# One maximum over three PSUM banks in the cross-attention of a two-layer decoder

## The chip, the cores and the metric

The kernel runs on one core of one Trainium2 chip. The metric is the device time of one execution in microseconds. The parts of a core are TensorE (PE, with its weight loads shown apart as PEld), VectorE (DVE), ScalarE (ACT), GpSimd (POOL) and SyncE (SP), which issues the DMAs. They run side by side, each through its own list of instructions in order, and wait for one another by semaphores.

## The reference

Two decoder layers over 32 sequences of 56 tokens with 128 features; each step is followed by a residual sum and a layer norm. The steps are self-attention, cross-attention over 1,500 context rows for each sequence, and a mixture of experts; then the same three kinds again in other variants. The change touches the two cross-attentions. What one of them computes, with 16 heads of 8 features:

```
q = (x @ Wq + bq).reshape(B, 56, 16, 8)
k = (ctx @ Wk + bk).reshape(B, 1500, 16, 8)
v = (ctx @ Wv + bv).reshape(B, 1500, 16, 8)
scores = einsum('bhqd,bhkd->bhqk', q, k) * scale      # layer 1: masked keys are -inf
out = einsum('bhqk,bhkd->bhqd', softmax(scores), v)
return out.reshape(B, 56, 128) @ Wo + bo
```

The softmax needs the maximum of each query's 1,500 scores, or a number near it.

## The kernel before, in words

The kernel is one program of twelve stages, one behind the other; `cross_attention` is called twice, once for each layer.

A cross-attention goes through 32 sequences in 16 turns of two, and each sequence through 8 pairs of heads. One pair of one sequence is a **unit**, so there are 256 units in each of the two calls. The queries of a pair are 2 x 56 = 112 columns. The 1,500 keys are three parts of 500, one for each of three PSUM banks.

For each unit the scores are computed twice. The first time queries lie on partitions and keys on columns (`bank[k][0:112, 0:500]`, L597, banks 0 to 2), and only their maximum is taken: VectorE reduces each bank to one column of `mx3` (L702), and a small reduction over the three columns gives the negated maximum `nmx` (L708). `shift_matmul` (L570) turns this column into a row, which it writes to partition 96 of bank 2, and `shift_copy` (L695) copies the row into the stack of queries. The second time keys lie on partitions (`scores_matmul`, L554, banks 3 to 5); the row then subtracts the maximum within the matmul itself, and ScalarE takes the exponential (L649) into `probs`. `pv_matmul` (L563) multiplies these by the values and collects in bank 6; `pv_copy` (L654) takes them out. The second computation runs two units behind the first (`LAG = 2`).

Bank 7 (`MISC`) serves the spare jobs, one in each slot: the keys of a sequence two ahead (`keys_matmul`, L538, in the slots of pairs 2, 3 and 4), the values of the next sequence (`values_matmul`, L544, pairs 5, 6 and 7) and the sums of a sequence done (`sum_matmul`, L576, pair 1). The slot of pair 0 has none. In the first turn there are no sums, in the last no keys, and in its second sequence no values. ScalarE copies the keys to `kf` (L637); VectorE rounds them (`key_round`, L691), GpSimd splits the rest into three bf16 parts (`split_keys`, L716 to L721), and SP's DMAs stack the parts (`stack_keys`, L743).

The order on each engine is written out by hand, in `tensor_slot`, `scalar_slot`, `vector_slot` and `gpsimd_slot`. TensorE's order in the slot of unit u is: maximum matmul into bank 0; scores 0 of unit u-2; probabilities x values, part 1, of unit u-3; shift matmul of unit u-1; maximum matmul into bank 1; scores 1; probabilities x values, part 2; maximum matmul into bank 2; scores 2; the spare job; probabilities x values, part 0, of unit u-2. The waits ahead of the maximum matmuls are these:

```
if not (first and w == 0):
    e.wait_ge(S["bank_max"], (u - 1) * KBANKS + k + 1)
    if k == SHIFT:
        e.wait_ge(S["shift_row"], u)
```

`bank_max` counts the reductions of single banks, `unit_max` the small reductions, `shift_row` the copies of the row. `SHIFT` is 2. VectorE's order in a slot is: reduction of bank 0, `shift_copy` of the unit before, reduction of bank 1, `key_round` where there is one, reduction of bank 2, small reduction.

Of the kernel before, what the change touches and what calls it, by code (L numbers as in the profile page):

```python
# [29 lines left out]
F32 = mybir.dt.float32  # L30
# [2 lines left out]
ACT = mybir.ActivationFunctionType  # L33
ALU = mybir.AluOpType
AX = mybir.AxisListType.X

SEQS, SEQ, D = 32, 56, 128
HEADS, HD = 16, 8
# [9 lines left out]
PAIRS = HEADS // 2  # L48
# [3 lines left out]
KB = 500  # L52
KBANKS = KEYS // KB
# [424 lines left out]

def cross_attention(nc, bank, name, W, qx_dram, mask_rows, at_dram, den_dram, consts, I):

# [11 lines left out]
    UT = 2 * PAIRS  # L496
    TURNS = SEQS // 2
    LAG = 2
    SUM_AT, K_AT, V_AT = 1, (2, 3, 4), (5, 6, 7)
    SCORES, PV, MISC = 3, 6, 7  # L500
    Q = 2 * SEQ
    SHIFT = KBANKS - 1
    with Stage(nc, name) as g:
        wk, wv, bk = g.sb("wk", [D, D]), g.sb("wv", [D, D]), g.sb("bk", [D, 1])
        ctx = [g.sb(f"ctx{i}", [D, KEYS]) for i in range(2)]
# [3 lines left out]
        qs = [g.sb(f"qstack{i}", [STACK, PAIRS, Q], BF16) for i in range(2)]  # L509
        vs = [g.sb(f"v{i}", [CH, CHUNKS, PAIRS, 2 * PR]) for i in range(2)]  # L510
        pt = [g.sb(f"probs{i}", [CH, CB, Q]) for i in range(KBANKS)]
        mx3 = [g.sb(f"mx3_{i}", [Q, KBANKS]) for i in range(2)]
        nmx = [g.sb(f"nmx{i}", [Q, 1], BF16) for i in range(2)]
        pv = [g.sb(f"pv{i}", [D, PAIRS, 2, SEQ]) for i in range(2)]
        att = g.sb("att", [48, PAIRS * SEQ])
        identb, sumq = consts["identb"], consts["sumq"]
        S = {n: g.sem(n) for n in (
            "weights_loaded", "rows_loaded", "ones_set", "ctx_loaded0", "ctx_loaded1", "k_ps", "k_f32", "k_rounded", "v_ps",
            "v_copied", "q_loaded0", "q_loaded1", "max_ps", "bank_max", "unit_max", "shift_ps", "shift_row",
            "score_ps", "probs", "pv_ps", "pv_copied", "sum_ps", "summed", "bias_loaded_sums_stored")}  # L520
        k_stacked = [[g.sem(f"k_stacked{i}_half{j}") for j in range(2)] for i in range(2)]
        P = Steps(g.sem("split_steps"), " ".join(f"rest{n} m{n} l{n} hh{n}" for n in range(KBANKS)))
# [57 lines left out]
        def tensor_slot(e, i, w, first, last):  # L580

            b, j = w // PAIRS, w % PAIRS
            seq, u = i * 2 + b, i * UT + w
            lb, lj, lu = (w - LAG) % UT // PAIRS, (w - LAG) % PAIRS, u - LAG
            pb, pj, pu = (w - LAG - 1) % UT // PAIRS, (w - LAG - 1) % PAIRS, lu - 1
            more = not (last and b == 1)
            for k in range(KBANKS):
                if k == 0:
                    if j % (PAIRS // 2) == 0:
                        e.wait_ge(k_stacked[b][j // (PAIRS // 2)], (i + 1) * KDMA)  # L590
                    if j == 0:
                        e.wait_ge(S[f"q_loaded{b}"], (i + 1) * QDMA)
                if not (first and w == 0):
                    e.wait_ge(S["bank_max"], (u - 1) * KBANKS + k + 1)
                    if k == SHIFT:
                        e.wait_ge(S["shift_row"], u)
                e.matmul(bank[k][0:Q, 0:KB], qs[b][:, j, :], ks[b][:, j, k * KB:(k + 1) * KB],  # L597
                         start=True, stop=True).then_inc(S["max_ps"], 1)
                if not (first and w < LAG):
                    scores_matmul(e, lu, lb, lj, k, first and w == LAG)  # L600
                if k < 2 and not (first and w < LAG + 1):
                    pv_matmul(e, pu, pb, pj, k + 1, first and w == LAG + 1)
                if k == 0 and not (first and w == 0):
                    shift_matmul(e, u - 1, (j - 1) % 2)
            if not (first and w == 0):
                spare_read(e, seq, b, j, first, last)
            if j in K_AT and not last:
                if j == K_AT[0]:
                    e.wait_ge(S[f"ctx_loaded{b}"], (i + 2) * 16)
                keys_matmul(e, b, K_AT.index(j))  # L610
            if j in V_AT and more:
                values_matmul(e, 1 - b, V_AT.index(j))
            if j == SUM_AT and not first:
                e.wait_ge(S["pv_copied"], (seq - 1) * PAIRS)
                sum_matmul(e, b)
            if not (first and w < LAG):
                if lj == 0:
                    e.wait_ge(S["v_copied"], (seq + 1) * KBANKS)
                pv_matmul(e, lu, lb, lj, 0, first and w == LAG)
# [65 lines left out]
        def key_round(e, seq, b, n, turn):  # L685

            e.wait_ge(S["k_f32"], seq * KBANKS + n + 1)
            if turn is not None and n == 0:
                for half in range(2):
                    e.wait_ge(k_stacked[b][half], (turn + 1) * KDMA)  # L690
            e.tensor_copy(kp[b][:, 0, n * KB:(n + 1) * KB], kf[:, n * KB:(n + 1) * KB]).then_inc(S["k_rounded"], 1)  # L691

        def shift_copy(e, u, b, j):
            e.wait_ge(S["shift_ps"], u + 1)
            e.tensor_copy(qs[b][SHIFT_ROW:SHIFT_ROW + 1, j, :], bank[SHIFT][SHIFT_ROW:SHIFT_ROW + 1, 0:Q]).then_inc(S["shift_row"], 1)  # L695

        def vector_slot(e, i, w, first, last):
            b, j = w // PAIRS, w % PAIRS
            seq, u = i * 2 + b, i * UT + w
            for k in range(KBANKS):  # L700
                e.wait_ge(S["max_ps"], u * KBANKS + k + 1)
                e.tensor_reduce(mx3[w % 2][:, k:k + 1], bank[k][0:Q, 0:KB], AX, ALU.max).then_inc(S["bank_max"], 1)  # L702
                if k == 0 and not (first and w == 0):
                    shift_copy(e, u - 1, (w - 1) % UT // PAIRS, (w - 1) % PAIRS)
                if k == 1 and j - 1 in K_AT and not last:
                    key_round(e, seq + 2, b, K_AT.index(j - 1), i)
            e.wait_ge(S["bank_max"], (u + 1) * KBANKS)
            e.tensor_reduce(nmx[w % 2][:, :], mx3[w % 2][:, :], AX, ALU.max, negate=True).then_inc(S["unit_max"], 1)  # L708


        def split_keys(e, seq, b):
# [56 lines left out]
        with nc.Block() as block:  # L768
# [16 lines left out]
            @block.tensor  # L785
            def _(e):
                e.wait_ge(S["rows_loaded"], 32)
                e.wait_ge(S["ones_set"], 2)
                e.wait_ge(S["weights_loaded"], 32)
                e.wait_ge(S["ctx_loaded0"], 16)  # L790

                for n in range(KBANKS):
                    if n:
                        e.wait_ge(S["k_f32"], n)
                    keys_matmul(e, 0, n)
                e.wait_ge(S["k_f32"], KBANKS)
                for n in range(KBANKS):
                    if n:
                        e.wait_ge(S["v_copied"], n)
                    values_matmul(e, 0, n)  # L800
                e.wait_ge(S["v_copied"], KBANKS)
                e.wait_ge(S["ctx_loaded1"], 16)
                for n in range(KBANKS):
                    if n:
                        e.wait_ge(S["k_f32"], KBANKS + n)
                    keys_matmul(e, 1, n)
                e.wait_ge(S["k_f32"], 2 * KBANKS)
                turns(e, tensor_slot)
                last = SEQS * PAIRS
                e.wait_ge(S["bank_max"], last * KBANKS)  # L810
                shift_matmul(e, last - 1, 1)
                for k in (1, 2):
                    pv_matmul(e, last - LAG - 1, 1, (last - LAG - 1) % PAIRS, k, False)
                for u in range(last - LAG, last):
                    for k in range(KBANKS):
                        scores_matmul(e, u, 1, u % PAIRS, k, False)
                        pv_matmul(e, u, 1, u % PAIRS, k, False)

                e.wait_ge(S["pv_copied"], last - PAIRS)
                sum_matmul(e, 0)  # L820
                e.wait_ge(S["pv_copied"], last)
                e.wait_ge(S["summed"], SEQS - 1)
                sum_matmul(e, 1)
# [938 lines left out]
def decoder(nc, I, out):  # L1762

    with ExitStack() as ctx:
        bank = [ctx.enter_context(nc.psum_tensor(f"bank{i}", [128, 512], F32)) for i in range(8)]
        sb = lambda n, shape, dt=F32: ctx.enter_context(nc.sbuf_tensor(n, shape, dt))
        consts = {"ident": sb("ident_sb", [128, 128]), "identb": sb("identb_sb", [128, 128], BF16),
                  "parity": sb("parity_sb", [128, 2]), "sumq": sb("sumq_sb", [128, 2, 48]), "minus_half": sb("minus_half_sb", [128, 4])}
# [2 lines left out]
        qx = [dram(f"query_operands{i}", (SEQS, PAIRS, SROWS, 2 * SEQ), BF16) for i in range(2)]  # L1771
        at = [dram(f"attended{i}", (D, TOKENS)) for i in range(2)]
        denominators = dram("attention_denominators", (D, TOKENS))
# [3 lines left out]
        mask, qkT, v, oT = dram("mask_rows", (SEQS, KEYS), BF16), dram("qkT", (D, 2, TOKENS)), dram("v1", (TOKENS, D)), dram("oT1", (D, TOKENS))  # L1777
        set_up(nc, consts, mask, cT[0], I)
        self_attention_0(nc, bank, I, x[0], qx[0], consts)
        cross_attention(nc, bank, "xa0", "L0_xattn_", qx[0], None, at[0], denominators, consts, I)  # L1780
        project_and_route(nc, bank, "rt0", 0, at[0], denominators, x[0], x[1], xT[0], cT[0], consts, I)
        experts(nc, bank, "ex0", 0, xT[0], cT[0], yT[0], consts, I)
        norm_and_project_1(nc, bank, yT[0], x[1], x[2], qkT, v, consts, I)
        causal_attention(nc, bank, qkT, v, oT, consts, I)
        project_1(nc, bank, oT, x[2], x[3], qx[1], consts, I)
        cross_attention(nc, bank, "xa1", "L1_xattn_", qx[1], mask, at[1], denominators, consts, I)
        project_and_route(nc, bank, "rt1", 1, at[1], denominators, x[3], x[4], xT[1], cT[1], consts, I)
        experts(nc, bank, "ex1", 1, xT[1], cT[1], yT[1], consts, I)
        final_norm(nc, bank, yT[1], x[4], out, consts)
# [67 lines left out]
```

## Time and profile before

| | |
|---|---|
| median of 3 runs | 3384.68 us (3380.59 to 3393.03) |
| profiled execution, span from first to last instruction | 3373.9 us |
| profiled execution, its own whole time | not given apart from the span; the median of the runs is 10.8 us above the span |
| TensorE busy, matmuls | 2622.7 us (78%), 25,656 matmuls |
| VectorE busy | 2072.3 us (61%), 4,033 instructions |
| ScalarE busy | 1426.5 us (42%) |
| GpSimd busy | 1172.3 us (35%) |
| mean granted TensorE clock | 0.857 of 2.4 GHz |
| cross-attentions, from where their clock is full | 387 to 1304 us and 2137 to 3053 us |

Busy shares are means over all stages. A stage is judged by its own stretch: there the engine without gaps sets the time. In the rows below, times are microseconds from the start of the span, and "mean ns" are nanoseconds. A row of the timeline gives start, duration, engine, line, operation, output and inputs, shapes, and the number of instructions merged in it; in brackets stands how long the engine had been idle, and what it waited for. Ends of matmuls are modelled by the profiler, and a matmul's row can overlap the next one.

### The profile page before, as it was taken

The page shows a single profiled execution, that of the slowest core. Times are in us where ns is not written, and L with a number is a line of the kernel's source. Part 1 is how long each engine was busy: PE and PEld are TensorE (multiplying, and loading weights), DVE is VectorE, ACT ScalarE, POOL GpSimd, SP SyncE. Part 2 cuts the span into 40 slices and gives each one's busy share as a digit, 9 for nine tenths or more (in the row PEclk, how much of TensorE's full clock was granted, in tenths as well). Part 3 has the DMA queues.
Part 4 walks back from the last instruction along what each step waited for, and adds up shares of the span by engine and source line. Part 5 has one row for each costly group of instructions (what it writes and reads, how often), then busy time and mean ns, then how long its engine had stood idle before and what let it go on. Part 6 is the DMA issues. An engine that isn't in the chain of part 4 may idle for free. (4 is left out here: it accounts for less than half of the span.)

```text
span 3373.9 us, 77071 instructions
## 1 busy us (share of the span) xinstructions
PE 2622.7 (78%) x25656; PEld 1619.0 (48%) x25656; DVE 2072.3 (61%) x4033; ACT 1426.5 (42%) x3034; POOL 1172.3 (35%) x1028
## 2 busy tenths in 40 slices
PE   1101799999999996299526761899999999995896
PEld 0100466666666664155214540566666666663453
DVE  7794577777777775644582221677777777775344
ACT  0100355555555553044212224455555555552342
POOL 3664333333333330099405431333333333320000
PEclk6555799999999997599866665899999999996898
DMA  0001555555565552277210013666555555551212
GB/s 20 22 27 41 114 115 111 113 115 110 116 118 113 112 103 62 63 178 175 70 53 14 16 39 94 119 116 116 112 118 113 113 112 113 113 98 51 84 55 62
DMA packets 238357, 304.48 MB, mean 90 GB/s; under 512 B 107103, under 2 KB 174735, under 8 KB 238271
## 3 DMA queue, kind: packets, MB, share of 16 engines
q1 hardware_dynamic: 238279, 303.50, 42.6%
q8 instruction: 42, 0.69, 0.1%
q14 instruction: 36, 0.29, 0.0%
HBM read 127.79 MB, written 28.17 MB: 46 GB/s over the span
## 5 line engine op out<-in xcount | busy, mean ns | idle before, releaser
L702 DVE TENSOR_REDUCE xa_mx<-bank 112x1 f32<-112x500 f32 x1536 | 1040.6, 678 | 488.1 <-PE bank L597 448.9
L649 ACT ACTIVATE xa_probs<-bank 125x448 f32<-125x448 f32 x1536 | 834.7, 543 | 787.9 <-PE bank L554 787.6
L554 PEld LDWEIGHTS bank<-xa_qstack,xa_kstack 98*125 98x125 bf16 x6144 | 597.4, 138 | 117.1 <-issue 4.6
L597 PE MATMUL bank<-xa_kstack,xa_qstack 98*112 98x500 bf16 x1536 | 645.3, 421 | 5.0 <-issue 4.7
L563 PE MATMUL bank<-xa_probs,xa_v 125*32 125x112 f32 x12288 | 614.9, 272 | 8.9 <-ACT xa_probs L649 7.6
L716 POOL TENSOR_TENSOR xa_krest<-xa_kf,xa_kparts 128x500 f32<-128x500 f32 x186 | 210.7, 1133 | 1142.3 <-DVE xa_kparts L691 1108.4
L554 PE MATMUL bank<-xa_qstack,xa_kstack 98*125 98x112 bf16 x6144 | 596.8, 220 | 0.0
L563 PEld LDWEIGHTS bank<-xa_probs,xa_v 125*32 125x32 f32 x12288 | 244.7, 108 | 279.3 <-ACT xa_probs L649 98.0
L1179 DVE TENSOR_TENSOR ex_weighted<-ex_relu,ex_cB 128x448 f32<-128x448 f32 x264 | 176.9, 671 | 250.6 <-ACT ex_relu L1171 227.2
L597 PEld LDWEIGHTS bank<-xa_kstack,xa_qstack 98*112 98x112 bf16 x1536 | 194.4, 127 | 263.0 <-issue 249.2
L538 PE MATMUL bank<-xa_ctx,xa_wk 128*128 128x500 f32 x384 | 217.8, 650 | 115.2 <-DMA xa_kstack<-in_key_rows 100.8
L1171 ACT ACTIVATE ex_relu<-bank,ex_b 128x448 f32<-128x448 f32 x264 | 167.2, 633 | 260.1 <-PE bank L1157 260.1
L1157 PE MATMUL bank<-ex_xT,ex_wu 128*128 128x448 f32 x528 | 246.6, 552 | 0.0
L720 POOL TENSOR_TENSOR xa_kparts<-xa_krest,xa_kparts 128x500 bf16<-128x500 f32 x186 | 211.6, 1138 | 27.0
L544 PE MATMUL bank<-xa_wv,xa_ctx 128*125 128x128 f32 x1536 | 216.4, 285 | 4.4 <-ACT xa_v L642 2.8
L1186 POOL TENSOR_TENSOR ex_squared<-ex_weighted,ex_relu 128x448 f32<-128x448 f32 x136 | 197.8, 1489 | 52.9 <-DVE ex_weighted L1179 52.4
L544 PEld LDWEIGHTS bank<-xa_wv,xa_ctx 128*125 128x125 f32 x1536 | 188.0, 192 | 8.6 <-ACT xa_kf L637 4.6
L331 PE MATMUL bank<-ident_sb,sa_o 112*128 112x112 f32 x16 | 4.0, 408 | 211.0 <-DVE sa_o L451 211.0
L637 ACT ACTIVATE xa_kf<-bank,xa_bk 128x500 f32<-128x500 f32 x192 | 129.0, 672 | 85.3 <-PE bank L538 85.3
L695 DVE CAST xa_qstack<-bank 1x112 bf16<-1x112 f32 x512 | 143.2, 280 | 17.4 <-PE bank L570 1.5
L1157 PEld LDWEIGHTS bank<-ex_xT,ex_wu 128*128 128x128 f32 x528 | 102.3, 194 | 102.6 <-issue 102.6
L721 POOL COPY xa_kparts<-xa_kparts 128x500 bf16<-128x500 bf16 x186 | 139.7, 751 | 0.0
(222 smaller groups left out, 2829.1 us busy)
## 6 DMA issues: line engine op xcount, KB each, us to landing
xa_kstack<-xa_kparts SPq DMA_DIRECT2D x1024, 140.6 KB, 4.1
xa_ctx<-in_ctxT SPq DMA_DIRECT2D x64, 750.0 KB, 4.2
ex_cB<-expert_weights SPq DMA_DIRECT2D x68, 448.0 KB, 5.6
xa_qstack<-query_operands SPq DMA_DIRECT2D x64, 168.0 KB
ex_cB<-expert_weights SPq DMA_DIRECT2D x8, 896.0 KB, 4.3
query_operands<-sa_qx SPq DMA_DIRECT2D x64, 84.0 KB
query_operands<-pr_qx SPq DMA_DIRECT2D x64, 84.0 KB
ex_wu<-in_up SPq DMA_DIRECT2D x66, 64.0 KB, 1.8
```

What stands on the lines that cost most here:

```text
L538: e.matmul(bank[MISC][:, 0:KB], wk[:, :], ctx[b][:, n * KB:(n + 1) * KB], start=True, stop=True).then_inc(S["k_ps"], 1)
L544: m = e.matmul(bank[MISC][0:CH, c * D:(c + 1) * D], ctx[b][:, lo:lo + CH], wv[:, :], start=True, stop=True)
L554: m = e.matmul(bank[SCORES + k][0:CH, c * Q:(c + 1) * Q], ks[b][:, j, lo:lo + CH], qs[b][:, j, :], start=True, stop=True)
L563: m = e.matmul(bank[PV][32 * c:32 * c + 2 * PR, 0:Q], vs[b][:, k * CB + c, j, :], pt[k][:, c, :], start=(k == 0), stop=(k == KBANKS - 1))
L597: e.matmul(bank[k][0:Q, 0:KB], qs[b][:, j, :], ks[b][:, j, k * KB:(k + 1) * KB], start=True, stop=True).then_inc(S["max_ps"], 1)
L649: e.activation(pt[k][:, :, :], bank[SCORES + k][0:CH, 0:CB * Q].rearrange("p (c q) -> p c q", c=CB), ACT.Exp).then_inc(S["probs"], 1)
L702: e.tensor_reduce(mx3[w % 2][:, k:k + 1], bank[k][0:Q, 0:KB], AX, ALU.max).then_inc(S["bank_max"], 1)
L716: e.tensor_tensor(krest[:, :], kf[:, cols], kp[b][:, 0, cols], ALU.subtract).then_inc(P.sem, P.one(f"rest{n}"))
L720: e.tensor_tensor(kp[b][:, 3, cols], krest[:, :], kp[b][:, 1, cols], ALU.subtract).then_inc(P.sem, P.one(f"l{n}"))
L1157: e.matmul(bank[UP + w % 4][:, 0:GROUP], wu[w // GROUPS % BUFS][:, :], xT[:, k, :], start=True, stop=True).then_inc(S["up_ps"], 1)
L1179: e.tensor_tensor(hc[w % RING][:, :], hr[w % RING][:, :], weight_of(w), ALU.mult).then_inc(S["weighted"], 1)
L1186: e.tensor_tensor(h2[w % RING][:, :], hc[w % RING][:, :], hr[w % RING][:, :], ALU.mult).then_inc(S["squared"], 1)
```

## The change

VectorE takes a unit's maximum with one instruction over the three banks, once all three are written, and negates it in the same instruction. The tile `mx3` and the semaphore `bank_max` go. The maximum matmul into bank 0 waits for the whole unit before (`unit_max`), and those into banks 1 and 2 need no wait of their own for it. On VectorE `shift_copy` comes first in the slot, and `key_round` comes last. The eight PSUM banks become one tensor `banks`, of which `bank[i]` are slices.

```diff
+AXY = mybir.AxisListType.XY
...
-def cross_attention(nc, bank, name, W, qx_dram, mask_rows, at_dram, den_dram, consts, I):
+def cross_attention(nc, banks, bank, name, W, qx_dram, mask_rows, at_dram, den_dram, consts, I):
...
-        mx3 = [g.sb(f"mx3_{i}", [Q, KBANKS]) for i in range(2)]
...
                 if not (first and w == 0):
-                    e.wait_ge(S["bank_max"], (u - 1) * KBANKS + k + 1)
+                    if k == 0:
+                        e.wait_ge(S["unit_max"], u)
                     if k == SHIFT:
                         e.wait_ge(S["shift_row"], u)
...
         def vector_slot(e, i, w, first, last):
             b, j = w // PAIRS, w % PAIRS
             seq, u = i * 2 + b, i * UT + w
-            for k in range(KBANKS):
-                e.wait_ge(S["max_ps"], u * KBANKS + k + 1)
-                e.tensor_reduce(mx3[w % 2][:, k:k + 1], bank[k][0:Q, 0:KB], AX, ALU.max).then_inc(S["bank_max"], 1)
-                if k == 0 and not (first and w == 0):
-                    shift_copy(e, u - 1, (w - 1) % UT // PAIRS, (w - 1) % PAIRS)
-                if k == 1 and j - 1 in K_AT and not last:
-                    key_round(e, seq + 2, b, K_AT.index(j - 1), i)
-            e.wait_ge(S["bank_max"], (u + 1) * KBANKS)
-            e.tensor_reduce(nmx[w % 2][:, :], mx3[w % 2][:, :], AX, ALU.max, negate=True).then_inc(S["unit_max"], 1)
+            if not (first and w == 0):
+                shift_copy(e, u - 1, (w - 1) % UT // PAIRS, (w - 1) % PAIRS)
+            e.wait_ge(S["max_ps"], (u + 1) * KBANKS)
+            e.tensor_reduce(nmx[w % 2][:, :], banks[0:Q, 0:KBANKS, 0:KB], AXY, ALU.max, negate=True).then_inc(S["unit_max"], 1)
+            if j - 1 in K_AT and not last:
+                key_round(e, seq + 2, b, K_AT.index(j - 1), i)
...
                 last = SEQS * PAIRS
-                e.wait_ge(S["bank_max"], last * KBANKS)
                 shift_matmul(e, last - 1, 1)
...
-        bank = [ctx.enter_context(nc.psum_tensor(f"bank{i}", [128, 512], F32)) for i in range(8)]
+        banks = ctx.enter_context(nc.psum_tensor("banks", [128, 8, 512], F32))
+        bank = [banks[:, i, :] for i in range(8)]
```

## Rows read from the trace of the kernel before

**Rows 1.** Table by stretch: busy time (instructions), granted clock, DMA share, both cross-attentions.

```profile
core 0: us, PE busy (x) PEld busy (x) DVE busy (x) ACT busy (x) POOL busy (x), PEclk, DMA share, GB/s
387.00:1304.00 917.00, 915.25 (x11191) 583.25 (x11190) 662.59 (x1356) 540.58 (x1227) 321.27 (x360) 1.00 0.57 109
2137.00:3053.00 916.00, 914.88 (x11172) 583.06 (x11176) 662.02 (x1355) 539.79 (x1225) 321.01 (x360) 1.00 0.57 110
```

**Rows 2.** Timeline of TensorE in steady cross-attention.

```profile
799.61 0.42 PE L597 MATMUL bank<-xa_kstack,xa_qstack 98*112 98x500 bf16 x1
...
801.41 0.42 PE L597 MATMUL bank<-xa_kstack,xa_qstack 98*112 98x500 bf16 x1
...
802.22 0.21 PE L570 MATMUL bank<-identb_sb,xa_nmx 112*1 112x112 bf16 x1
802.36 0.42 PE L597 MATMUL bank<-xa_kstack,xa_qstack 98*112 98x500 bf16 x1
...
803.26 0.42 PE L597 MATMUL bank<-xa_kstack,xa_qstack 98*112 98x500 bf16 x1
...
805.09 0.42 PE L597 MATMUL bank<-xa_kstack,xa_qstack 98*112 98x500 bf16 x1
...
808.78 0.42 PE L597 MATMUL bank<-xa_kstack,xa_qstack 98*112 98x500 bf16 x1
...
814.31 0.42 PE L597 MATMUL bank<-xa_kstack,xa_qstack 98*112 98x500 bf16 x1
...
815.25 0.42 PE L597 MATMUL bank<-xa_kstack,xa_qstack 98*112 98x500 bf16 x1
...
817.10 0.42 PE L597 MATMUL bank<-xa_kstack,xa_qstack 98*112 98x500 bf16 x1
...
819.64 0.42 PE L597 MATMUL bank<-xa_kstack,xa_qstack 98*112 98x500 bf16 x1
```

**Rows 3.** Timeline of VectorE in the same stretch.

```profile
801.86 0.68 DVE L702 TENSOR_REDUCE xa_mx<-bank 112x1 f32<-112x500 f32 x1 [0.84 <-PE bank L597]
...
803.48 0.91 DVE L691 CAST xa_kparts<-xa_kf 128x500 bf16<-128x500 f32 x1
...
809.23 0.68 DVE L702 TENSOR_REDUCE xa_mx<-bank 112x1 f32<-112x500 f32 x1 [0.96 <-PE bank L597]
```

**Rows 4.** Groups by line and shape, VectorE, whole span: busy us, mean ns of one.

```profile
L702 DVE TENSOR_REDUCE xa_mx<-bank 112x1 f32<-112x500 f32 x1536 | 1040.6, 678 | 488.1 <-PE bank L597 448.9
...
L708 DVE TENSOR_REDUCE xa_nmx<-xa_mx 112x1 bf16<-112x3 f32 x512 | 81.2, 159 | 17.6
...
L430 DVE TENSOR_REDUCE sa_S<-sa_prod 112x256 f32<-112x2048 f32 x16 | 35.4, 2274 | 0.0
...
L432 DVE TENSOR_REDUCE sa_mx<-sa_S 112x64 f32<-112x1024 f32 x4 | 4.9, 1220 | 0.1
```

**Rows 5.** Timeline of all engines, end of the second cross-attention.

```profile
3051.30 0.42 PE L597 MATMUL bank<-xa_kstack,xa_qstack 98*112 98x500 bf16 x1
...
3052.47 0.16 DVE L708 TENSOR_REDUCE xa_nmx<-xa_mx 112x1 bf16<-112x3 f32 x1
3052.75 0.08 PEld L570 LDWEIGHTS bank<-identb_sb,xa_nmx 112*1 112x1 bf16 x1 [0.68 <-DVE xa_mx L702]
3052.78 0.21 PE L570 MATMUL bank<-identb_sb,xa_nmx 112*1 112x112 bf16 x1 [0.47 <-DVE xa_nmx L708]
```

**Rows 6.** Timeline of TensorE and VectorE, start of the first cross-attention.

```profile
372.79 2.08 PE L597 MATMUL bank<-xa_kstack,xa_qstack 98*112 98x500 bf16 x4 [2.52 <-issue]
...
373.47 1.85 DVE L702 TENSOR_REDUCE xa_mx<-bank 112x1 f32<-112x500 f32 x3 [2.00 <-PE bank L597]
...
383.47 2.03 PE L538 MATMUL bank<-xa_ctx,xa_wk 128*128 128x500 f32 x2 [3.23 <-DMA xa_ctx<-in_ctxT]
...
385.97 0.66 PE L597 MATMUL bank<-xa_kstack,xa_qstack 98*112 98x500 bf16 x1
...
386.67 0.68 DVE L702 TENSOR_REDUCE xa_mx<-bank 112x1 f32<-112x500 f32 x1 [5.93 <-PE bank L597]
...
387.53 0.42 PE L597 MATMUL bank<-xa_kstack,xa_qstack 98*112 98x500 bf16 x1
```

**Rows 7.** Waits of GpSimd, whole span: us in total, times, longest.

```profile
POOL xa_krest L716 <- DVE xa_kparts L691: 1108.4, 62, 50.5
```

**Rows 8.** Table by stretch (columns as in rows 1), end of the second cross-attention.

```profile
3052.00:3054.00 2.00, 1.27 (x29) 0.76 (x28) 0.88 (x3) 1.00 (x3) 0.00 (x0) 1.00 0.00 0
3054.00:3056.00 2.00, 0.99 (x20) 0.62 (x20) 0.00 (x0) 0.86 (x2) 0.00 (x0) 1.00 0.04 8
3056.00:3058.00 2.00, 1.37 (x23) 0.81 (x16) 0.00 (x0) 0.70 (x2) 0.00 (x0) 0.65 0.00 0
3058.00:3060.00 2.00, 1.37 (x16) 0.86 (x14) 0.00 (x0) 0.64 (x2) 0.00 (x0) 0.50 0.00 0
```

More of the change, by code:

```diff
@@ L518, in cross_attention @@
             "weights_loaded", "rows_loaded", "ones_set", "ctx_loaded0", "ctx_loaded1", "k_ps", "k_f32", "k_rounded", "v_ps",
-            "v_copied", "q_loaded0", "q_loaded1", "max_ps", "bank_max", "unit_max", "shift_ps", "shift_row",
+            "v_copied", "q_loaded0", "q_loaded1", "max_ps", "unit_max", "shift_ps", "shift_row",
             "score_ps", "probs", "pv_ps", "pv_copied", "sum_ps", "summed", "bias_loaded_sums_stored")}
@@ L1779, in decoder @@
         self_attention_0(nc, bank, I, x[0], qx[0], consts)
-        cross_attention(nc, bank, "xa0", "L0_xattn_", qx[0], None, at[0], denominators, consts, I)
+        cross_attention(nc, banks, bank, "xa0", "L0_xattn_", qx[0], None, at[0], denominators, consts, I)
         project_and_route(nc, bank, "rt0", 0, at[0], denominators, x[0], x[1], xT[0], cT[0], consts, I)
@@ L1785, in decoder @@
         project_1(nc, bank, oT, x[2], x[3], qx[1], consts, I)
-        cross_attention(nc, bank, "xa1", "L1_xattn_", qx[1], mask, at[1], denominators, consts, I)
+        cross_attention(nc, banks, bank, "xa1", "L1_xattn_", qx[1], mask, at[1], denominators, consts, I)
         project_and_route(nc, bank, "rt1", 1, at[1], denominators, x[3], x[4], xT[1], cT[1], consts, I)
```

## The prediction

> **What bounds the kernel now.** I read the page's busy shares first, then a table by stretch, then the instructions of TensorE and VectorE in order of time in one cross-attention sequence. VectorE is busy 61% of the span and TensorE 78%, but those shares mix stages. The change touches cross-attention alone, so the stretch table decides: in the two cross-attentions TensorE has work for 915.25 of 917 us and for 914.88 of 916, at a granted clock of 1.00, while VectorE is busy for about 662 us of each [rows 1]. So TensorE's stream sets the time of these 1,833 us. VectorE has over a quarter of it to spare, and a saving there by itself buys nothing. What counts is whether TensorE is ever made to wait.
>
> A unit is one head pair of one sequence. I call its three maximum matmuls (L597) M0, M1 and M2, and a slot is the time from one unit's M0 to the next one's. The timeline gives M0 at 801.41, M1 at 802.36, M2 at 803.26 and the next M0 at 805.09 [rows 2]. From M0 to M2 it is 1.85 us in every slot. What differs is the part from M2 to the next M0, because that holds the spare job [rows 2]:
> - key projection (slots 2, 3, 4): 801.41 - 799.61 = 1.80, slot 3.65
> - value projection (slots 5, 6, 7): 805.09 - 803.26 = 1.83, slot 3.68
> - no spare job (slot 0): 815.25 - 814.31 = 0.94, slot 2.79
> - sum matmuls (slot 1): 819.64 - 817.10 = 2.54, slot 4.39
>
> Eight slots are 29.2 us, and TensorE has no gap in them. Today M0 of the next unit needs only bank 0 of this unit to be read, which ended long before: after M0 at 801.41 that reduction begins at 801.86 and ends at 802.54, some 2.5 us before 805.09 [rows 2, 3]. The same holds for the other two banks.
>
> **The change part by part.**
>
> *VectorE's work.* It removes three reductions of 500 at 678 ns and one of 3 at 159 ns, 2.19 us a unit [rows 4], and adds one of 1,500. No row shows a reduction of 1,500 out of PSUM. The two sizes of the loop give (678 - 159) / 497 = 1.044 ns an element and 156 ns to start; that makes 1500 x 1.044 + 156 = 1.72 us. From below: 1,024 elements take 1,220 ns and 2,048 take 2,274 [rows 4], 1.029 ns an element, which makes 1.71 us. From above: if each bank costs the whole start again, 3 x 678 = 2.03 us. I take 1.72, because the widest rows show no cost that grows with the number of pieces: the 2,048 are read as many short pieces into 256 outputs. VectorE thus saves 0.47 us a unit, or 240 us over 512 units. All of it lies under TensorE's stream, so I count it as nothing.
>
> *The wait.* The new instruction cannot begin before M2 is done, and it gives back all three banks only at its end. Next unit's M0 writes bank 0, so it now waits for `unit_max`. The chain from M2 to the next M0 is:
> - M2's start to the reduction's start, where VectorE was idle: 809.23 - 808.78 = 0.45 us [rows 2, 3]
> - the reduction: 1.72 us
> - VectorE's end to TensorE's start: in the last unit the small reduction ends at 3052.47 + 0.16 = 3052.63 and the weights that need it start at 3052.75, 0.12 us [rows 5]
>
> Together 2.29 us. TensorE works in order, so everything behind M0 waits as well: the scores, the probability times value matmuls, the shift matmul and the spare job. Under the chain lies only what is issued after M2: 0.94, 1.80, 1.83 or 2.54 us. Each slot becomes 1.85 + max(2.29, that part): 4.14 us where it was 2.79, 3.65 or 3.68, and 4.39 where it is 4.39.
>
> *Count of slots.* One layer has 256. The first three (units 0 to 2) are excluded: TensorE then waits anyway for the context of a later sequence, 3.23 us until 383.47 [rows 6], and the longer slots fit ahead of that. Of the other 253, the first two sequences have no sums and the last turn has no keys and, in its second half, no values. That leaves 41 with no spare job, 89 with keys, 93 with values and 30 with sums. As a check: 41 x 2.79 + 89 x 3.65 + 93 x 3.68 + 30 x 4.39 = 913 us, against 917 in the stretch table, which also has the end of the stage [rows 1]. The price per layer is:
> - 41 x 1.35 = 55.4
> - 89 x 0.49 = 43.6
> - 93 x 0.46 = 42.8
> - 30 x 0
>
> That is 141.8 us, and 283.6 for both. At the end of each stage the shift matmul of the last unit comes 2.29 us behind M2 in place of 3052.78 - 3051.30 = 1.48 [rows 5]: 0.8 us, twice. Sum: +285 us.
>
> *What is moved.* `shift_copy` now runs before the long reduction. The shift matmul starts 0.81 us behind M0 (802.22 against 801.41) and lasts 0.21, the copy lasts 0.28, so it is done some 1.3 us behind M0, and M2, which waits for it, comes at 1.85: no wait. `key_round` moves behind the long reduction. It takes 0.91 us where it is slow [rows 3] and begins 2.17 us behind M2. Behind it in VectorE's queue stands the next `shift_copy`, whose shift matmul ends 2.29 + 0.81 + 0.21 = 3.31 us behind M2; `key_round` is done at 3.08 at worst. Without that cover a late one would move M2. GpSimd's split waits for `key_round` and starts about 2 us later; GpSimd now waits 1,108 us in all for it [rows 7], and its keys are for the sequence after next. No DMA is moved, and SP's queue gets its releases in the same order. The waits taken from M1 and M2 were always met. The tensor declarations only rename the eight banks.
>
> The profiled execution has a span of 3373.9 us, and no whole time of its own is given; the median of the runs is 10.8 us above that span. So the span should become 3659, and the time 3384.7 + 285 = 3670 us, 8.4% slower.
>
> **The rivals.**
>
> *A. The reduction costs a start per bank.* At 2.03 us the chain is 2.60, a slot 4.45, and the sum slots grow by 0.06: 446 x 0.31 + 60 x 0.06 = 142 us more, 3812. For it: no row spans banks. Against it: the many-piece rows above.
>
> *B. The clock falls in the thin slots.* TensorE would be idle 0.46 to 0.49 us of each slot with a projection, but 1.35 of 4.14 with no spare job. In the trace, 3052 to 3056, with TensorE busy 1.27 and 0.99 of 2 us, still has 1.00; after it the clock goes to 0.65 and 0.50 [rows 8]. At 0.50, M0 to M1 takes 387.53 - 385.97 = 1.56 in place of 0.95, and M0 to the reduction 0.70 in place of 0.45 [rows 6]. M0 to M2 is then about 3.04 and a slot without spare job 3.04 + 0.70 + 1.72 + 0.12 = 5.58, 1.44 more. For all 82 such slots that is 118 us more, 3788. Against it: such a slot stands alone among seven fuller ones, except for the last six of each stage, and TensorE at 1.2 GHz leaves almost no gap, and behind such a stretch the maximum matmul goes back from 0.66 to 0.42 us [rows 6]. I expect a part at most. The page "TensorE: Matmul & The Clock Gate" of the Trainium skill, section "A second HAM failure mode: psum-queue depth-cycling", tells of a 512-column kernel in which short idle times between groups of matmuls made the clock go back and forth. By that rule this rival's 3788 would be nearer than 3670; the trace before has no such gaps in its steady part, so it neither agrees nor disagrees.
>
> *C. Not slower.* VectorE reads the three banks at once. To stay within 0.5% (17 us) the reduction must take under 0.58 us, since the 82 thin slots then lose (0.57 + 0.58 - 0.94) = 0.21 each. At exactly a third of the elements' time, 156 + 521 = 0.68 us, the loss would be 82 x 0.31 = 25 us, 3410. Against it: every reduction in the trace goes at 1.03 to 1.11 ns an element, whatever its shape [rows 4]. The page "VectorE: DVE Perf Modes" of the Trainium skill, section "Rules for kernel authors", advises a lower count of VectorE operations rather than fewer semaphores. By that rule the 240 us of VectorE are a gain; the rows agree on the amount, and rows 1 say that it isn't on the path.
>
> *D. Dearer hand-overs.* TensorE restarts empty, with its weights not loaded ahead. The first reduction of the stage begins 373.47 - 372.79 = 0.68 us behind its M0, which followed an idle TensorE [rows 6], against 0.70 in a running stream at the same clock, so I see no surcharge; if there were 0.1 us in each of 446 slots it would be 45 us, 3715.
>
> **How the numbers follow.** Chances: forecast 0.70 (its own range 3640 to 3700, from 1.71 us and a hand-over 0.05 shorter to one 0.05 longer), A 0.06, B in some part 0.12, C 0.02, D 0.10. The bound from below is 3640; above I go to 3765, which takes in D, and B up to about four fifths, and leaves out A and all of C. A measurement of this kernel tells about 0.5% from no change, and only C ends inside that: slower 0.97, same 0.02, faster 0.01.
>
> **What would show it.** One reduction per unit of 1.70 to 1.74 us; weights of L597 waiting for VectorE in seven slots of eight, some 0.46 us with a projection and 1.35 without; M0 to M0 4.14 us in these and 4.39 in the sum slot; both cross-attentions near 1,058 us in place of 917; VectorE's busy time 240 us lower; the granted clock still near 1.00. Wrong would make me: a duration near 2.0 (A) or below 1 (C), a clock of 0.5 to 0.9 in steady slots (B), M0 to M2 away from 1.85, or M2 waiting for `shift_row`.

## The result and the profile after

The changed kernel takes 3777.05 us in the median of 4 runs (3772.34 to 3779.76), the kernel before 3388.51 beside it. The ratio is 1.114 (95% interval 1.112 to 1.116): 388.5 us slower, where 285 were forecast. The range ended at 3765, so the time lies outside it.

The profile page of the changed kernel: its busy times, and two of its costliest groups, the new reduction and the maximum matmuls. After the bar stand busy us and mean ns of one, then idle us ahead of them and what ended it:

```profile
PE 2801.2 (74%) x25656; PEld 1687.1 (45%) x25656; DVE 1817.3 (48%) x2497; ACT 1432.8 (38%) x3034; POOL 1303.3 (35%) x1028
...
L704 DVE TENSOR_REDUCE xa_nmx<-banks 112x1 bf16<-112x1500 f32 x512 | 882.0, 1723 | 539.8 <-PE banks L598 539.8
L598 PE MATMUL banks<-xa_kstack,xa_qstack 98*112 98x500 bf16 x1536 | 678.0, 442 | 229.0 <-DVE xa_nmx L704 224.0
```

The maximum matmuls of the kernel before:

```profile
L597 PE MATMUL bank<-xa_kstack,xa_qstack 98*112 98x500 bf16 x1536 | 645.3, 421 | 5.0 <-issue 4.7
```

The reduction takes 1,723 ns, as worked out from two sizes. VectorE's busy time fell from 2072.3 to 1817.3 us, and the kernel got slower nonetheless. The reductions take 1040.6 + 81.2 - 882.0 = 240 us less, and `key_round` 30 less, 110.6 us before and 80.4 after. (That is 15 more than the 255 by which the busy time fell; where these 15 lie isn't shown.) TensorE's maximum matmuls waited 224 us for the new reduction, where before they stood idle 5.0 us in all. But their own busy time grew too: 442 ns each in place of 421, for the same shape. This points to another clock.

The table by stretch (columns as in rows 1); the first line ends at 1440 us, some 50 us before the last units of the first cross-attention, the second line takes in nearly the whole of the second:

```profile
387.00:1440.00 1053.00, 950.61 (x10703) 584.58 (x10699) 513.73 (x574) 520.88 (x1177) 385.32 (x360) 0.94 0.49 95
2330.00:3450.00 1120.00, 1008.36 (x11188) 619.72 (x11188) 537.17 (x599) 544.70 (x1228) 387.12 (x360) 0.92 0.47 92
```

Against [rows 1] TensorE has gaps, and its granted clock is 0.94 and 0.92 in place of 1.00. From its first to its last maximum matmul a cross-attention takes 1120.2 and 1125.1 us, where it took 927.5 and 928.0 before: 390 us more, so the whole loss lies there. Where the clock falls, the timeline of TensorE shows (with one row of VectorE, the reduction of the thin slot), here from a projection slot through the thin slot (pair 0) and the sum slot (pair 1) to the next projection slot:

```profile
817.90 0.42 PE L598 MATMUL banks<-xa_kstack,xa_qstack 98*112 98x500 bf16 x1 [0.33 <-DVE xa_nmx L704]
...
819.75 0.42 PE L598 MATMUL banks<-xa_kstack,xa_qstack 98*112 98x500 bf16 x1
...
821.98 0.42 PE L598 MATMUL banks<-xa_kstack,xa_qstack 98*112 98x500 bf16 x1 [0.33 <-DVE xa_nmx L704]
...
823.83 0.42 PE L598 MATMUL banks<-xa_kstack,xa_qstack 98*112 98x500 bf16 x1
...
824.29 1.72 DVE L704 TENSOR_REDUCE xa_nmx<-banks 112x1 bf16<-112x1500 f32 x1 [0.95 <-PE banks L598]
...
826.07 0.55 PE L598 MATMUL banks<-xa_kstack,xa_qstack 98*112 98x500 bf16 x1 [1.23 <-DVE xa_nmx L704]
...
827.58 0.66 PE L598 MATMUL banks<-xa_kstack,xa_qstack 98*112 98x500 bf16 x1
...
829.12 0.66 PE L598 MATMUL banks<-xa_kstack,xa_qstack 98*112 98x500 bf16 x1
...
830.13 3.14 PE L576 MATMUL banks<-xa_pv,sumq_sb 128*48 128x448 f32 x4
833.20 0.40 PE L563 MATMUL banks<-xa_probs,xa_v 125*32 125x112 f32 x8
833.53 0.42 PE L598 MATMUL banks<-xa_kstack,xa_qstack 98*112 98x500 bf16 x1
```

And the clock of the same stretch, in the table by stretch:

```profile
823.00:824.00 1.00, 1.00 (x15) 0.69 (x15) 0.28 (x1) 1.00 (x3) 0.00 (x0) 1.00 0.77 270
824.00:826.00 2.00, 0.84 (x13) 0.45 (x12) 1.71 (x1) 0.84 (x3) 0.00 (x0) 1.00 0.48 198
826.00:829.00 3.00, 2.94 (x27) 1.91 (x27) 0.29 (x2) 0.85 (x2) 0.00 (x0) 0.54 0.00 0
829.00:833.00 4.00, 4.00 (x14) 1.36 (x9) 1.72 (x1) 1.03 (x3) 0.00 (x0) 0.50 0.31 56
833.00:836.00 3.00, 3.00 (x42) 1.96 (x42) 0.45 (x2) 1.64 (x4) 0.00 (x0) 0.99 0.95 132
```

The projection slot from 817.90 to 821.98 is the forecast one, a little shorter: M2 at 819.75 to the next M0 at 821.98 is 2.23 us, TensorE idle for the last 0.33. The thin slot has the long gap, 1.23 us where 1.35 were forecast. Right behind that gap, within 826 to 829, the clock falls to half (1.2 GHz), and it stays there until 833: the slot that starts at 826.07 takes 833.53 - 826.07 = 7.46 us in place of the forecast 4.39. These 3.07 us are the whole difference of this sequence to the shortest (36.05 against 32.97, below). The sum matmuls alone take 3.14 us where the same four take 1.70 at full clock. TensorE has no gap in that slot: it is slow, not waiting.

It isn't so in every sequence. Measured between the starts of the reductions on VectorE, the eight slots of a sequence last 32.97, 36.05, 34.55, 34.48 and 36.02 us in five successive sequences, and these five values come back in the same order for most of the first cross-attention. The smallest is seven slots of 4.08 and one of 4.39. So the same gap, at the same place of the program, costs between 0 and 3.1 us. The mean is 34.81, 1.84 above the smallest.

### The profile page after: what moved, and what is told of

It reads as the page before. It is cut to its first block and busy times, and to the rows that moved or that the text cites. A ratio compares the mean times of both kernels' runs of the same rounds, so it can differ in the third digit from the quotient of the medians.

```text
span 3772.7 us, 73623 instructions
## 1 busy us (share of the span) xinstructions
PE 2801.2 (74%) x25656; PEld 1687.1 (45%) x25656; DVE 1817.3 (48%) x2497; ACT 1432.8 (38%) x3034; POOL 1303.3 (35%) x1028
## 5 line engine op out<-in xcount | busy, mean ns | idle before, releaser
L650 ACT ACTIVATE xa_probs<-banks 125x448 f32<-125x448 f32 x1536 | 834.8, 543 | 1173.7 <-PE banks L554 1173.7
L704 DVE TENSOR_REDUCE xa_nmx<-banks 112x1 bf16<-112x1500 f32 x512 | 882.0, 1723 | 539.8 <-PE banks L598 539.8
L598 PE MATMUL banks<-xa_kstack,xa_qstack 98*112 98x500 bf16 x1536 | 678.0, 442 | 229.0 <-DVE xa_nmx L704 224.0
L554 PEld LDWEIGHTS banks<-xa_qstack,xa_kstack 98*125 98x125 bf16 x6144 | 633.5, 146 | 123.6 <-issue 28.0
L563 PE MATMUL banks<-xa_probs,xa_v 125*32 125x112 f32 x12288 | 640.1, 282 | 8.9 <-ACT xa_probs L650 7.6
L554 PE MATMUL banks<-xa_qstack,xa_kstack 98*125 98x112 bf16 x6144 | 630.9, 229 | 0.0
L563 PEld LDWEIGHTS banks<-xa_probs,xa_v 125*32 125x32 f32 x12288 | 250.0, 110 | 303.1 <-ACT xa_probs L650 138.1
L718 POOL TENSOR_TENSOR xa_kparts<-xa_krest,xa_kparts 128x500 bf16<-128x500 f32 x186 | 317.2, 1705 | 27.0
L538 PE MATMUL banks<-xa_ctx,xa_wk 128*128 128x500 f32 x384 | 220.5, 658 | 112.2 <-DMA xa_kstack<-in_key_rows 100.0
L1154 PE MATMUL banks<-ex_xT,ex_wu 128*128 128x448 f32 x528 | 243.8, 546 | 0.0
L544 PE MATMUL banks<-xa_wv,xa_ctx 128*125 128x128 f32 x1536 | 218.3, 287 | 4.3 <-ACT xa_v L643 2.8
```

Of the source, the lines that this page charges most:

```text
L538: e.matmul(bank[MISC][:, 0:KB], wk[:, :], ctx[b][:, n * KB:(n + 1) * KB], start=True, stop=True).then_inc(S["k_ps"], 1)
L544: m = e.matmul(bank[MISC][0:CH, c * D:(c + 1) * D], ctx[b][:, lo:lo + CH], wv[:, :], start=True, stop=True)
L554: m = e.matmul(bank[SCORES + k][0:CH, c * Q:(c + 1) * Q], ks[b][:, j, lo:lo + CH], qs[b][:, j, :], start=True, stop=True)
L563: m = e.matmul(bank[PV][32 * c:32 * c + 2 * PR, 0:Q], vs[b][:, k * CB + c, j, :], pt[k][:, c, :], start=(k == 0), stop=(k == KBANKS - 1))
L650: e.activation(pt[k][:, :, :], bank[SCORES + k][0:CH, 0:CB * Q].rearrange("p (c q) -> p c q", c=CB), ACT.Exp).then_inc(S["probs"], 1)
L704: e.tensor_reduce(nmx[w % 2][:, :], banks[0:Q, 0:KBANKS, 0:KB], AXY, ALU.max, negate=True).then_inc(S["unit_max"], 1)
```

## The experiments

Two theories stood against each other for these 388 us. **Wait and clock**: TensorE waits under a chain of 2.23 us behind M2, and behind the long gap of the thin slot the clock is down for some us, which slows work that waits for nothing. **Wait alone or instruction**: the wait, or the wide read, costs all of it. Four kernels came first; the kernel before took 3385.19 us beside them.

**Fill the thin slots.** Edit to the changed kernel:

```diff
+    FILL = 5
...
+            if not (j in K_AT and not last) and not (j in V_AT and more) and not (j == SUM_AT and not first):
+                for _ in range(FILL):
+                    e.matmul(bank[MISC][0:Q, 0:KB], qs[b][:, j, :], ks[b][:, j, 0:KB], start=True, stop=True)
```

> The changed kernel with five further 500-column bf16 matmuls (about 1.05 us at the full clock) in each slot that has no spare job; their output in bank 7 is read by nobody. They lie in the time in which TensorE waits there anyway. Theory (the empty time in the thin slot lets TensorE's clock fall, and the slots behind it then run at half clock): the clock stays at 1.00, slots are 4.08 us and sum slots 4.39, so 32.97 us for every sequence in place of a mean of 34.8 (62 x 1.85 = 115 us less) and 4.08 in place of 5.65 in the last thin slots (some 28 us less): about 3635 us. Rival (the clock isn't the cause: the long slots come from the wait itself or from the DMAs that fall there): no change, 3777 us, or slower, as TensorE has more to do.

Measured: 3643.6 us, ratio 1.076 (1.074 to 1.078). TensorE does more and the kernel gets 133 us faster. The table by stretch and the timeline of this kernel, around the slots of pairs 0 and 1:

```profile
837.00:841.00 4.00, 3.88 (x45) 2.35 (x45) 1.92 (x3) 2.17 (x5) 0.00 (x0) 1.00 0.57 192
841.00:845.00 4.00, 3.85 (x36) 2.12 (x36) 1.92 (x3) 1.77 (x4) 0.00 (x0) 1.00 0.01 2
```

```profile
841.15 0.42 PE L599 MATMUL banks<-xa_kstack,xa_qstack 98*112 98x500 bf16 x1 [0.21 <-DVE xa_nmx L708]
...
843.57 1.70 PE L577 MATMUL banks<-xa_pv,sumq_sb 128*48 128x448 f32 x4
...
845.53 0.42 PE L599 MATMUL banks<-xa_kstack,xa_qstack 98*112 98x500 bf16 x1
```

The gap of the thin slot is 0.21 us, the clock stays at 1.00, the sum matmuls take 1.70 us and the sum slot 845.53 - 841.15 = 4.38. From the third on, the sequences of both cross-attentions last 32.97 to 33.1 us, without the pattern of five. From its first to its last maximum matmul a cross-attention takes 1058.0 and 1057.9 us, and over these stretches, their slow first microseconds included, the granted clock is 0.99, as before the change, where the changed kernel has 0.92. Nothing of the chain has changed, so the 133 us belong to the clock, and what is left, 258 us over the kernel before, belongs to the wait.

**Split the sums.** The two halves of `sum_matmul` go to slots 0 and 1:

```diff
-            m.then_inc(S["sum_ps"], 1)
+            if halves[-1] == 1:
+                m.then_inc(S["sum_ps"], 1)
...
-            if j == SUM_AT and not first:
+            if j in (0, SUM_AT) and not first:
                 e.wait_ge(S["pv_copied"], (seq - 1) * PAIRS)
-                sum_matmul(e, b)
+                sum_matmul(e, b, (j,))
```

`(j,)` is the half to do, and the semaphore goes up with the second half only.

> The changed kernel with the two halves of the sum matmuls in slot 0 and slot 1 instead of both in slot 1, so that no slot of the steady part is without a spare job. Clock theory: TensorE's part behind M2 is about 1.74 us in both slots, under the chain of 2.23; all eight slots are 4.08 us, 32.65 a sequence; the clock stays at 1.00 but in the last turn: 3777 - 115 - 60 x 0.31 = about 3643 us. Rival (clock not caused by the thin slot): only the 0.31 us of the sum slot are saved, 3758 us.

Measured: 3657.54 us, ratio 1.079 (1.076 to 1.082): the kernel's own work in the place of the filling. This edit too takes some 120 us off, where the rival without the clock had only the 0.31 us of each sum slot, 19 in all. Steady sequences last 32.67 us, every slot 4.08. The expectation was 3643. It had the clock down in the last turn alone, and in the second cross-attention the second sequence lasts 38.36 us with the clock down as well. In the last turn, where thin slots follow one another, the clock is down again; the table by stretch of this kernel:

```profile
1349.00:1360.00 11.00, 9.87 (x121) 6.61 (x122) 5.73 (x5) 5.62 (x14) 4.37 (x6) 1.00 0.00 1
1360.00:1370.00 10.00, 8.39 (x98) 5.07 (x97) 4.28 (x5) 4.50 (x10) 0.00 (x0) 0.90 0.60 96
1370.00:1380.00 10.00, 8.17 (x71) 5.03 (x69) 3.73 (x3) 3.23 (x7) 0.00 (x0) 0.50 0.82 149
```

Its slots there are 5.61, 5.72 and 5.66 us between the starts of the reductions, against the 5.58 that the prediction worked out for a thin slot at half clock.

**The wait alone.** The kernel before, with this one edit:

```diff
-                    e.wait_ge(S["bank_max"], (u - 1) * KBANKS + k + 1)
+                    if k == 0:
+                        e.wait_ge(S["unit_max"], u)
```

> The kernel before, its three reductions and the small one kept, with one edit: M0 of the next unit waits for the whole unit's maximum (unit_max). The chain behind M2 is 0.46 + 0.68 + 0.03 + 0.16 + 0.1 = 1.4 us in place of 2.23. Theory (what counts is how much of the maximum lies behind M2): projection and sum slots keep 3.65, 3.68 and 4.39, the thin slots go from 2.79 to about 3.3, so 82 x 0.5 = 41 us, with a few us for slots in which key_round stands ahead of the last reduction: 3430 to 3445 us, at a clock of 1.00. Rival (the wait for the whole unit is what costs, whatever VectorE runs behind it): most of the 388 us, above 3600.

Measured: 3431.73 us, ratio 1.013 (1.011 to 1.015), 47 us over the kernel before. Its timeline of TensorE, a thin slot:

```profile
823.61 0.42 PE L598 MATMUL bank<-xa_kstack,xa_qstack 98*112 98x500 bf16 x1
...
825.46 0.42 PE L598 MATMUL bank<-xa_kstack,xa_qstack 98*112 98x500 bf16 x1
826.84 0.42 PE L598 MATMUL bank<-xa_kstack,xa_qstack 98*112 98x500 bf16 x1 [0.38 <-DVE xa_nmx L709]
```

The thin slot is 826.84 - 823.61 = 3.23 us, its gap 0.38, its chain behind M2 826.84 - 825.46 = 1.38 in place of 2.23, and the clock between 600 and 1000 us is 1.00. Waiting for the whole unit costs little while only one of its three reductions is left behind M2.

**Another order.** The changed instruction stays; TensorE's slot is reordered. In place of M0, scores 0, probabilities x values 1, shift matmul, M1, scores 1, probabilities x values 2, M2, scores 2 it now reads as below; the spare job and probabilities x values 0 follow as before:

```diff
+            if not (first and w == 0):
+                shift_matmul(e, u - 1, (j - 1) % 2)
+            maximum(0)
+            maximum(1)
+            score(0)
+            if not (first and w == 0):
+                e.wait_ge(S["shift_row"], u)
+            maximum(2)
+            for k in (1, 2):
+                if not (first and w < LAG + 1):
+                    pv_matmul(e, pu, pb, pj, k, first and w == LAG + 1)
+                score(k)
```

`maximum(k)` is the maximum matmul into bank k, `score(k)` the call of `scores_matmul`; `unit_max` is waited for in `shift_matmul`.

> The changed kernel with another order on TensorE in each slot: shift matmul, M0, M1, scores 0, M2, probabilities x values 1, scores 1, probabilities x values 2, scores 2, spare job, probabilities x values 0. The same instructions; the single reduction of 1,500 stays. Behind M2 there is now about 0.9 us more work. Theory (the loss is TensorE's wait under a chain of 2.23 us and the clock that follows from it): projection slots are TensorE's own 3.65 and 3.68 again, sum slots 4.39, thin slots about 0.95 + 2.23 = 3.2: 3388 + 82 x 0.4 = about 3420 us, clock 1.00. Rival (the instruction over three banks is dear in itself, or a TensorE that writes while it reads gets slower): stays above 3600.

Measured: 3420.3 us, ratio 1.010 (1.007 to 1.012). With the very instruction that came with 388 us, the price is 35. Slots are 3.67 and 3.70 us with a projection, 4.41 with sums, and 3.02 in the thin one. The timeline of TensorE through the thin slot, with the reduction on VectorE:

```profile
822.00 0.63 PE L588 MATMUL banks<-xa_kstack,xa_qstack 98*112 98x500 bf16 x2
...
823.10 1.72 DVE L709 TENSOR_REDUCE xa_nmx<-banks 112x1 bf16<-112x1500 f32 x1 [0.70 <-PE banks L588]
...
824.64 0.40 PE L563 MATMUL banks<-xa_probs,xa_v 125*32 125x112 f32 x8 [0.19 <-ACT xa_pv L660]
824.88 0.21 PE L570 MATMUL banks<-identb_sb,xa_nmx 112*1 112x112 bf16 x1
825.02 0.63 PE L588 MATMUL banks<-xa_kstack,xa_qstack 98*112 98x500 bf16 x2
...
825.71 0.38 PE L588 MATMUL banks<-xa_kstack,xa_qstack 98*112 98x500 bf16 x1
```

Here TensorE waits 0.19 us for ScalarE, and the reduction, which ends at 824.82, comes just ahead of the shift matmul at 824.88. The expectation had 3.2 us for this slot: it put 0.95 us from the shift matmul to M2, and the rows show 825.71 - 825.02 = 0.69 from M0 to M2, 0.83 from the shift matmul.

Two more kernels followed, beside a kernel before of 3387.31 us.

**Order and split together**, the two edits above in one kernel:

```diff
+            maximum(0)
+            maximum(1)
+            score(0)
...
+            if j in (0, SUM_AT) and not first:
```

> The changed instruction with both edits: the other TensorE order of the run before, and the sum matmuls split over slots 0 and 1. There the slots were 3.67, 3.70, 3.02 (thin) and 4.41 us, 29.5 a sequence. Theory (TensorE's stream is the bound as soon as the chain is covered): slots 0 and 1 become about 3.02 - 0.19 + 0.8 = 3.6 to 3.7 each, a sequence 29.4 to 29.5, and the time 3390 to 3410 us, not below the kernel before, since TensorE's work is the same and VectorE's saving of 240 us lies beside it. Rival (VectorE's saving shows once the wait is gone): below 3370 us.

Measured: 3405.84 us, ratio 1.0052 (1.0035 to 1.0069). From 600 to 1000 us TensorE is busy without a gap and VectorE 58% of the time:

```profile
600.00:1000.00 400.00, 400.00 (x4821) 242.74 (x4821) 231.63 (x259) 229.04 (x532) 157.31 (x168) 1.00 0.58 113
```

VectorE's saving is all there and buys nothing. This kernel is still 18.5 us above the one before. Its steady sequences last 29.41 us, where the kernel before has 29.18 and 29.26 in turn; over some 60 sequences that is about 11 us. The rest isn't divided further.

**Two banks and one.** The change in the form that leaves TensorE's order alone:

```diff
                     if k == 0:
-                        e.wait_ge(S["unit_max"], u)
+                        e.wait_ge(S["pair_max"], u)
                     if k == SHIFT:
+                        e.wait_ge(S["last_max"], u)
...
+            e.wait_ge(S["max_ps"], u * KBANKS + 2)
+            e.tensor_reduce(mx2[w % 2][:, 0:1], banks[0:Q, 0:2, 0:KB], AXY, ALU.max).then_inc(S["pair_max"], 1)
             e.wait_ge(S["max_ps"], (u + 1) * KBANKS)
-            e.tensor_reduce(nmx[w % 2][:, :], banks[0:Q, 0:KBANKS, 0:KB], AXY, ALU.max, negate=True).then_inc(S["unit_max"], 1)
+            e.tensor_reduce(mx2[w % 2][:, 1:2], bank[2][0:Q, 0:KB], AX, ALU.max).then_inc(S["last_max"], 1)
...
+            e.tensor_reduce(nmx[w % 2][:, :], mx2[w % 2][:, :], AX, ALU.max, negate=True).then_inc(S["unit_max"], 1)
```

> One VectorE instruction over banks 0 and 1 (1,000 elements) once M1 is done, one over bank 2, and the small one over two columns; TensorE's order is that of the kernel before. M0 waits for the pair, M2 for bank 2. The pair takes 156 + 1.044 x 1000 = 1.20 us; its chain runs from M1: 0.45 + 1.20 + 0.06 = 1.71 us, against 0.90 + 0.94 = 1.84 to the next M0 even in a thin slot. Theory (a read over several banks costs only where its end gates what TensorE needs next): no wait, slots 2.79, 3.65, 3.68 and 4.39, clock 1.00, 3375 to 3400 us. Rival (reading over a bank border, or holding two banks at once, costs by itself): 3450 us or more.

Measured: 3389.95 us, ratio 1.0001 (0.9990 to 1.0012). Its group of pair reductions on VectorE, and its timeline of TensorE through the thin slot:

```profile
L706 DVE TENSOR_REDUCE xa_mx<-banks 112x1 f32<-112x1000 f32 x512 | 614.2, 1200 | 34.2 <-PE banks L600 6.5
```

```profile
814.47 0.42 PE L600 MATMUL banks<-xa_kstack,xa_qstack 98*112 98x500 bf16 x1
...
815.42 0.42 PE L600 MATMUL banks<-xa_kstack,xa_qstack 98*112 98x500 bf16 x1
...
816.33 0.42 PE L600 MATMUL banks<-xa_kstack,xa_qstack 98*112 98x500 bf16 x1
...
817.26 0.42 PE L600 MATMUL banks<-xa_kstack,xa_qstack 98*112 98x500 bf16 x1
```

1,000 elements over two banks take 1,200 ns, on the line through the other sizes. The thin slot is 817.26 - 814.47 = 2.79 us, as before the change, and no maximum matmul in this stretch waits. None of the versions beats the kernel before: TensorE's stream is its bound, and no edit made that shorter.

## Why the prediction was right, and where it was wrong

- **VectorE's cost, right.** 1.72 us was forecast for the reduction, 1,723 ns measured; rival A (2.03) falls, and so does C, which needed less than 0.58. One reading under C is wrong: the "1.03 to 1.11 ns an element" of every reduction. By [rows 4] the whole durations of the three larger sizes give 1.11 to 1.36, and 1.03 to 1.04 once the start of 156 ns is taken off; the sum used the latter.
- **VectorE's saving hidden under TensorE, right.** 240 us less in the reductions, as forecast, and a slower kernel; with the wait gone, as in the kernel with order and split, it still doesn't show.
- **The chain behind M2, right in kind, 0.06 us too long.** Forecast 2.29, measured 2.23. The term that was off is the hand-over from VectorE to TensorE: 0.12 us had been read from a weight load of the small matmul L570 [rows 5], and with M0 it is 826.07 - (824.29 + 1.72) = 0.06. Over 446 slots this is 27 us less than forecast.
- **The count of slots, one too many.** The last unit of a layer has no M0 behind it, so 40 slots without a spare job are lengthened, not 41: 2.7 us less in both layers.
- **M0 to M2 unchanged, right at full clock.** 823.83 - 821.98 = 1.85.
- **`shift_copy` and `key_round`, right.** In the timeline M2 doesn't wait for the copied row, and no maximum matmul of the steady part waits for keys that GpSimd delivered later.
- **The clock stays at 1.00, wrong.** This is the step that failed, and with it the total. The sum has no term for it. The prediction had the mechanism as rival B, but it gave it 0.12 and argued that a thin slot stands alone among seven fuller ones, and that the clock comes back behind a stretch at 1.2 GHz. It does come back, but one gap of 1.2 us in a sequence is enough to bring it down in four sequences of five, and the fill shows the price: 133 us. B also looked for the loss in the wrong place. It charged a thin slot 1.44 us each. In steady sequences the thin slot's own work is done when the clock falls, and it is the sum slot behind it that pays, with 3.14 us of sum matmuls in place of 1.70 and its own M0 to M2 at 3.05 in place of 1.85. Slot by slot, the changed kernel is 129 us above the filled one, 96 of them in the sum slots of the steady sequences and 24 in the last turns. There, where thin slots follow one another, they do pay as B said (5.65 us, B had 5.58). That B's 118 comes near the 133 is in good part luck.
- **The sum.** 285 forecast, less 27 for the hand-over and 3 for the count, is 255 for the wait; the filled kernel is 258 above the one before. The clock adds 133. The two measured parts make 391, against 388.5, since the kernel before took 3385.19 us beside the one and 3388.51 beside the other.
- **Rival D, wrong in sign.** It had a dearer hand-over to an empty TensorE; the measured one is 0.06 us cheaper than the 0.12 that was read.

The page "TensorE: Matmul & The Clock Gate" of the Trainium skill, section "A second HAM failure mode: psum-queue depth-cycling", tells of short idle times between groups of matmuls that make the clock go back and forth. The runs agree: with gaps of 1.23 us in the thin slots the granted clock is 0.94 and 0.92 in the mean and 0.50 from 829 to 833 us, and with the gaps filled it is 1.00 from 837 to 845 us, the same slots. For this kernel it spoke for rival B, 3788 us, and 3777 were measured, where the forecast was 3670. The prediction left the rule open because the trace of before had no such gaps in its steady part; that was a reason for doubt, not a reason against.

The page "VectorE: DVE Perf Modes" of the Trainium skill, section "Rules for kernel authors", advises a lower count of VectorE operations. Here 1,536 fewer instructions took 255 us off VectorE's busy time, and were no guide to the kernel's time.

## What to carry to other kernels

Merging reads of several PSUM banks makes the release of the first bank wait for the last, so price the chain from the last write to the release against the work that the writer has queued behind that write, slot by slot; the thinnest slot loses most. Where the sum leaves TensorE gaps like the 1.23 us here, give the clock a term of its own, and charge it to the work *behind* the gap. If the instruction count is worth having, merge only the banks that are written first, as in the two-and-one kernel, or move independent work behind the last write.

## What the runs showed of the hardware that wasn't expected

- The same gap of about 1.2 us costs nothing or up to 3.1 us: in five sequences 32.97, 36.05, 34.55, 34.48 and 36.02 us, repeating. With gaps of 0.2 to 0.4 us in seven slots of eight, in the filled kernel, the clock stayed at 1.00 from the third sequence on.
- The clock came back at 833 us in the timeline above, after TensorE had worked without a gap since 826. With thin slots one behind another, in the last turn of the split kernel, it stayed at 0.50 from 1370 to 1380 us, with TensorE busy 8.17 of 10 us.
- Five matmuls in each thin slot, whose result nobody reads, made the kernel 133 us faster.
- A reduction over PSUM costs 156 ns and 1.044 ns an element whether it reads one bank (678 ns for 500), two (1,200 for 1,000) or three (1,723 for 1,500): no price for a bank border shows.
- One of GpSimd's instructions in `split_keys` (L720 before, L718 after, the same shapes) takes 1,705 ns in the mean where it took 1,138, and GpSimd is busy 1303 us in place of 1172. No run looks for the cause, and in the steady part no maximum matmul waits for the keys.
